# Output biases of a mixture of experts entered once through the turned route weights, and a softmax of two written with tanh

## The diff under test

In MoE 1, the four bias rows are no longer loaded with the experts; all four come in one tile `be2` with the constants. `leave` loses the bias matmul of each token tile. Instead, after `leave(0)`, TensorE turns `comb` (two transposes), ScalarE copies the result to `combT` ahead of the activations of expert 2, TensorE multiplies it with `be2` after `leave(1)` (one product of 4 rows for each token tile), and VectorE adds the product to `xres` in one wide operation after the add of expert 1. In the route, the exponential of the second softmax becomes a tanh of half the difference, with the GELU's table loaded ahead of it, and two VectorE steps follow where four did. In MoE 0, only the semaphore of the last route step changes.

```diff
@@ route_steps: exps
         act.activation(pr[:, :, 0:experts], lg[:, :, 0:experts], ACT.Exp).then_inc(expd, 1)
         if softmax_of_top:
+            act.preload_act_table_set("gelu_and_others")
             act.wait_ge(chain, 6 + 2 * NT + 1)
-            act.activation(w[:, 1, :], w[:, 0, :], ACT.Exp).then_inc(two_exp, 1)
+            act.activation(w[:, 1, :], w[:, 0, :], ACT.Tanh, scale=0.5).then_inc(top_tanh, 1)
@@ route_steps: weights
             step(dve.tensor_tensor(w[:, 0, :], top[:, :, 1], top[:, :, 0], ALU.subtract))
-            dve.wait_ge(two_exp, 1)
-            step(dve.tensor_scalar(mx[:, :], w[:, 1, :], 1.0, None, ALU.add))
-            step(dve.reciprocal(mx[:, :], mx[:, :]))
-            step(dve.tensor_scalar(w[:, 0, :], mx[:, :], scale, None, ALU.mult))
-            step(dve.tensor_tensor(w[:, 1, :], w[:, 1, :], w[:, 0, :], ALU.mult))
+            dve.wait_ge(top_tanh, 1)
+            step(dve.tensor_scalar(w[:, 0, :], w[:, 1, :], -0.5 * scale, 0.5 * scale, ALU.mult, ALU.add))
+            step(dve.tensor_scalar(w[:, 1, :], w[:, 1, :], 0.5 * scale, 0.5 * scale, ALU.mult, ALU.add))
...
-        step(dve.tensor_tensor(comb[:, :, :], comb[:, :, :], hot[:, :, :], ALU.add))
+        dve.tensor_tensor(comb[:, :, :], comb[:, :, :], hot[:, :, :], ALU.add).then_inc(comb_done, 1)
+        dve.wait_ge(comb_done, 1)
@@ load_expert
-    if not glu:
-        sp.dma_start(slot["bias"][0:1, :], W["b_dn"][e:e + 1, :]).then_inc(slot["landed"].sem, 16)
@@ expert_phase: tensor
                 for f in range(FT):
-                    ins = pe.matmul(o, hid[e % 2][:, f, t * P:(t + 1) * P], w_dn[s][:, f, :], start=(f == 0), stop=(glu and f == FT - 1))
-                if not glu:
-                    ins = pe.matmul(o, K["onerow"], b_dn[s][0:1, :], start=False, stop=True)
+                    ins = pe.matmul(o, hid[e % 2][:, f, t * P:(t + 1) * P], w_dn[s][:, f, :], start=(f == 0), stop=(f == FT - 1))
             ins.then_inc(s_dn.sem, 1)
+
+        def turn_weights():
+            pe.wait_ge(comb_done, 1)
+            for t in range(NT):
+                ins = pe.transpose(bank[7][0:E8, t * P:(t + 1) * P], comb[:, t, :], K["ident"])
+            ins.then_inc(s_ct.sem, 1)
+
+        def biases():
+            pe.wait_ge(*s_ctc.at(0, 1))
+            for t in range(NT):
+                ins = pe.matmul(bank[6][:, t * D:(t + 1) * D], combT[0:experts, t * P:(t + 1) * P], K["be2"][0:experts, :], start=True, stop=True)
+            ins.then_inc(s_bias.sem, 1)
...
                 if e >= 1 and f == 1:
                     leave(e - 1)
+                    if not glu and e == 1:
+                        turn_weights()
+                    if not glu and e == 2:
+                        biases()
@@ expert_phase: scalar
-        else:
-            act.preload_act_table_set("gelu_and_others")
         for e in range(experts):
+            if not glu and e == 2:
+                act.wait_ge(*s_ct.at(0, 1))
+                act.copy(combT[:, :], bank[7][0:E8, 0:NT * P]).then_inc(s_ctc.sem, 1)
@@ expert_phase: vector
             if e >= 1:
                 add(e - 1)
+            if not glu and e == 2:
+                dve.wait_ge(*s_bias.at(0, 1))
+                dve.wait_ge(*s_add.at(e - 1, NT))
+                dve.tensor_tensor(xres[:, :, :], xres[:, :, :], bank[6][:, 0:NT * D].rearrange("p (t d) -> p t d", t=NT), ALU.add).then_inc(s_biased.sem, 1)
+                dve.wait_ge(*s_biased.at(0, 1))
```

More of the change, by code:

```diff
@@ L1042, in route_steps @@
     w = sb("w", [P, 2, NT])
-    logits_done, chain, expd, two_exp = sem("logits"), sem("chain"), sem("exp"), sem("exp2")
+    logits_done, chain, expd, top_tanh, comb_done = sem("logits"), sem("chain"), sem("exp"), sem("tanh"), sem("weights")
     L = bank[7][:, 0:NT * experts].rearrange("p (t e) -> p t e", e=experts)
@@ L1102, in weights @@
             step(dve.tensor_tensor(d[:, :, :], d[:, :, :], wide(w[:, i, :], E8), ALU.mult))
-        step(dve.tensor_tensor(comb[:, :, :], comb[:, :, :], hot[:, :, :], ALU.add))
-    return logits, exps, weights
+        dve.tensor_tensor(comb[:, :, :], comb[:, :, :], hot[:, :, :], ALU.add).then_inc(comb_done, 1)
+        dve.wait_ge(comb_done, 1)
+    return logits, exps, weights, comb_done
 def expert_slot(nc, alloc, semaphore, name, s, F, glu):
     return {"in": alloc(f"{name}_w_in{s}", [P, 2 if glu else 1, 2, F]), "down": alloc(f"{name}_w_down{s}", [P, F // P, D]),
-            "bias": None if glu else alloc(f"{name}_b_down{s}", [1, D]), "landed": Signal(semaphore(f"{name}_landed{s}"), 48)}
+            "landed": Signal(semaphore(f"{name}_landed{s}"), 48 if glu else 32)}
 def load_expert(sp, W, slot, e, glu):
@@ L1138, in expert_phase @@
     slots = slots + [expert_slot(nc, lambda n, shape: ctx.enter_context(nc.sbuf_tensor(n, shape, F32)), lambda n: new_semaphore(nc, T, n), name, i, F, glu) for i in range(early, SLOTS)]
-    w_in, w_dn, b_dn, landed = ([slot[k] for slot in slots] for k in ("in", "down", "bias", "landed"))
-    logits, exps, weights = route
+    w_in, w_dn, landed = ([slot[k] for slot in slots] for k in ("in", "down", "landed"))
+    logits, exps, weights, comb_done = route
     th = [sb(f"th{s}", [P, TB]) for s in range(2)]
@@ L1147, in expert_phase @@
     s_add = signal("added", NT)
+    if not glu:
+        combT = sb("combT", [E8, NT * P])
+        s_ct, s_ctc, s_bias, s_biased = (signal(m, 1) for m in ("weights_turned", "weights_kept", "biases", "biases_added"))
     block = ctx.enter_context(nc.Block())
@@ L1168, in enter @@
             if f == 0:
-                pe.wait_ge(*landed[s].at(e // SLOTS, 48))
+                pe.wait_ge(*landed[s].at(e // SLOTS, 48 if glu else 32))
             if i >= IN:
@@ L1700, in two_layers @@
         K["gqa_qkv"], K["gqa_out"] = sb("gqa_qkv", [P, 2, 384]), sb("gqa_out", [P, 2, D])
-        K["be1"] = sb("be1", [P, E1, F1 // P])
+        K["be1"], K["be2"] = sb("be1", [P, E1, F1 // P]), sb("be2", [E1, D])
         bo = T["bo"] = sb("bo", [P, D])
@@ L1711, in two_layers @@
                   (K["gqa_out"][:, :, :], W["out_kernel"].rearrange("(k p) e -> p k e", p=P)),
-                  (K["be1"][:, :, :], W["be1"])] + [(K[m][:, :], W[m]) for m in ("bq", "bk", "bv")]
+                  (K["be1"][:, :, :], W["be1"]), (K["be2"][:, :], W["be2"])] + [(K[m][:, :], W[m]) for m in ("bq", "bk", "bv")]
         for name, a, w in (("q_kernel", 0, 256), ("k_kernel", 256, 64), ("v_kernel", 320, 64)):
@@ L1716, in two_layers @@
         W0 = {"gate": W["moe0_gate"], "up": W["moe0_up"], "down": W["moe0_down"]}
-        W1 = {"up": W["we1"], "down": W["we2"], "b_dn": W["be2"]}
+        W1 = {"up": W["we1"], "down": W["we2"]}
         moe0_slots = [expert_slot(nc, sb, nc.alloc_semaphore, "moe0", i, F0, True) for i in range(2)]
```

## What the kernel has to compute

```python
def _moe(h, w_gate, we1, be1, we2, be2):
    x = h.reshape(-1, d)                      # 256 tokens x 256
    raw = jax.nn.softmax(x @ w_gate, axis=-1) # E = 4 experts
    top_vals, top_idx = jax.lax.top_k(raw, TOP_K)   # TOP_K = 2
    w = jax.nn.softmax(top_vals, axis=-1)
    comb = jnp.zeros((t, E), x.dtype).at[jnp.arange(t)[:, None], top_idx].add(w)
    hmid = jax.nn.gelu(jnp.einsum('td,edi->tei', x, we1) + be1[None], approximate=False)
    eout = jnp.einsum('tei,eid->ted', hmid, we2) + be2[None]
    out = jnp.einsum('te,ted->td', comb, eout)
    return out.reshape(b, s, d)
```

## Where the time went without the edit

| | |
|---|---|
| time, median of 3 runs | 581.92 us (579.66, 581.92, 601.97) |
| the profiled execution's own time | 580.49 us |
| its span on the slowest core (core 2) | 578.7 us |
| spans of the 8 cores | 566.8 to 578.7 us |
| TensorE (PE) busy over the span | 500.3 us, 86% |
| PE busy in 549.70 to 555.50 us (start of MoE 1) | 4.58 of 5.80 us |
| PE busy in 555.50 to 565.80 us | 10.25 of 10.30 us |
| granted TensorE clock in 549.70 to 565.80 us | 1.00 |
| lowest of the span's 40 slices, granted clock in tenths | 7 (slice 31), 5 (slice 28) |
| the four loads of a bias row | issued at 416.2 to 421.6 us |

### Its profile

How to read it: one execution, slowest core, us unless ns; L and a number is a source line. 1 busy time by engine, 2 the same in 40 slices (tenths; PEclk the granted TensorE clock), 3 DMA queues, 4 the chain that set the end, 5 groups by cost and what they waited for, 6 DMA issues and landing times. The chain is left out here.

```text
span 578.7 us, 15080 instructions; the slowest of 8 cores (566.8 to 578.7 us)
## 1 busy us (share of the span) xinstructions
PE 500.3 (86%) x6082; PEld 377.6 (65%) x6082; DVE 332.0 (57%) x907; ACT 229.8 (40%) x570; POOL 135.8 (23%) x240
## 2 busy tenths in 40 slices
PE   6659897998989899987979999989969688888895
PEld 4547675766667666664648888864337577777563
DVE  1577888688888888984033222223125677766232
ACT  1636565473847464742222111113532223322421
POOL 1243544235262625351000000001003222222000
PEclk9958899899999999998989999999979899999998
DMA  6720202011020200043006533006950000000000
GB/s 156 227 98 4 84 3 100 6 29 75 3 104 2 102 3 22 3 127 114 1 2 218 200 127 109 1 0 224 316 186 2 0 2 0 2 1 1 0 2 18
DMA packets 24077, 38.70 MB, mean 67 GB/s; under 512 B 4420, under 2 KB 17480, under 8 KB 22344
## 3 DMA queue, kind: packets, MB, share of 16 engines
q1 hardware_dynamic: 24008, 37.73, 20.1%
HBM read 37.46 MB, written 0.26 MB: 65 GB/s over the span
## 5 line engine op out<-in xcount | busy, mean ns | idle before, releaser
L252 POOL TENSOR_TENSOR KQ<-KQ,tot 128x128 f32<-128x128 f32 (+1 forms) x112 | 60.1, 553 | 96.6 <-PE psum L361 72.1
L324 PE MATMUL psum<-xT,w_proj 128*128 128x256 f32 x256 | 67.5, 405 | 4.0 <-DMA w_proj<-in_Wqkvg 4.0
L1174 PE MATMUL psum<-xT,moe_w_in 128*128 128x256 f32 x288 | 64.3, 380 | 0.0
L813 DVE TENSOR_TENSOR KQP<-KQP,tot 128x256 f32<-128x256 f32 x96 | 52.3, 583 | 17.1 <-issue 14.1
L1174 PEld LDWEIGHTS psum<-xT,moe_w_in 128*128 128x128 f32 x288 | 54.4, 190 | 7.9 <-issue 0.7
L59 PE MATMUL psum<-table 128*128 128x384 f32 x122 | 49.3, 534 | 8.3 <-PEq L52 5.7
L324 PEld LDWEIGHTS psum<-xT,w_proj 128*128 128x128 f32 x256 | 47.4, 196 | 11.6 <-issue 4.7
L361 PE MATMUL psum<-KQP,KQ 128*32 128x32 f32 (+2 forms) x1472 | 38.7, 215 | 11.2 <-DVE KQP L813 4.3
L361 PEld LDWEIGHTS psum<-KQP,KQ 128*32 128x32 f32 (+1 forms) x1472 | 29.3, 119 | 29.2 <-DVE near L846 11.5
L1236 DVE TENSOR_TENSOR moe_hid<-moe_th,psum 128x256 f32<-128x256 f32 x32 | 13.4, 421 | 57.9 <-ACT moe_th L1212 57.9
L1576 POOL TENSOR_TENSOR mha_qk<-mha_turned,mha_crossed 128x256 f32<-128x256 f32 x32 | 23.2, 725 | 72.9 <-DVE mha_crossed L1633 72.9
(11 more groups left out here) (281 smaller groups left out, 986.9 us busy)
## 6 DMA issues: line engine op xcount, KB each, us to landing
w_proj<-in_Wqkvg SPq DMA_DIRECT2D x7, 1024.0 KB, 5.8
moe_w_in<-in_moe_gate SPq DMA_DIRECT2D x8, 512.0 KB, 4.5
moe_w_in<-in_moe_up SPq DMA_DIRECT2D x8, 512.0 KB, 6.0
moe_w_down<-in_moe_down SPq DMA_DIRECT2D x8, 512.0 KB, 6.2
w_out<-in_Wo SPq DMA_DIRECT2D x8, 256.0 KB, 3.7
mha_wq<-in_wq SPq DMA_DIRECT2D x1, 2048.0 KB, 9.5
mha_wk<-in_wk SPq DMA_DIRECT2D x1, 2048.0 KB, 15.8
mha_wv<-in_wv SPq DMA_DIRECT2D x1, 2048.0 KB, 22.2
```

The lines of the kernel that those rows point to most:

```text
L252: pool.tensor_tensor(k, k, by, ALU.mult).then_inc(s_kr.sem, 1)
L324: ins = pe.matmul(head(bk, e), w_proj[n % 2][:, m, k, e * P:(e + 1) * P], xT[:, k, :], start=(k == 0), stop=(k == 1))
L813: dve.tensor_tensor(kq, kq, by, ALU.mult).then_inc(s_kq.sem, 1)
L1174: ins = pe.matmul(bank[i % IN][:, m * TB:(m + 1) * TB], w_in[s][:, m, k, f * P:(f + 1) * P], xT[:, k, :], start=(k == 0), stop=(k == 1))
```

## Forecast, written ahead of the run

TensorE was taken to set the second MoE's pace; 6.1 + 1.1 - 1.3 - 0.6 = 5.3 us less gave 576.6 from the median 581.92, 575.2 from the profiled 580.49; forecast 576.0 us, 573.0 to 579.5 in 8 of 10 cases.

## Timing with the edit

The kernel after takes 579.08 us in the median of 20 runs, the kernel before 584.58 us in the median of 20. That is faster, by less than 2%.

A forecast was written before the change was run, and what follows sets the result against it.

The forecast's parts named there:

- the bias pairs: TensorE's stream in the second MoE: each pair of bias matmuls costs about 0.77 us; eight pairs go, 6.1 us less.
- the table load: Before the second MoE's first GELU: the 1.28 us load is over before the tanh's input is there, 1.1 us less.
- the transposes: Added on TensorE in the second MoE: two transposes, 0.6 us more, estimated from the pair of bias matmuls.
- the new bias products: Added on TensorE in the second MoE: four small matmuls in two pairs with one pause around them, about 1.3 us more.
- The pair costs more than its columns: TensorE's stream in the second MoE: a pair of bias matmuls, about 0.77 us, includes a pause of the stream on each side.
- Copy, wide add and semaphores: On ScalarE and VectorE, which idle in the steady part of the second MoE: no time added to the sum.
- The throttle as the way to the other side: Second MoE: denser stream runs at 0.7 clock, 7 or 8 us more, near 584 us; slower by over 2% had chance 0.03.

## Afterwards

### Why the prediction was right, and where its terms were off

The prediction said 576.0 us, 573.0 to 579.5, faster by less than 2%. Measured were a median of 579.08 us and a ratio of 0.989, which is about 6.4 us less (4.7 to 8.1), where its sum had 5.3. It holds in its direction and its mechanism, and the sum lies in the measured interval. That the absolute time lies in the range is in part luck: it is 0.4 us inside the upper end, and the kernel before itself went from 581.92 us in three runs to 584.58 us in twenty. Of its four terms, the bias pairs were priced too low, the table load too low on some cores and far too high on the others, the transposes too high, and the new bias products nearly right.

The main cause: TensorE sets the pace of the second MoE, and the eight bias pairs of one row each, with the pauses around them, left its stream. The stage here is the second MoE from its first VectorE step to the end of its last scaled add. With this part alone it took 18.7 us on a core with full clock, where it took 23.6 us before and 17.3 us after the whole change: 4.9 of 6.3 us. The other 1.4 us came from the GELU's table load, which the tanh allows to start earlier: with that part alone the stage took 22.2 us.

- *A bias pair costs 0.77 us, eight of them 6.1 us.* It was about 0.81. From the first output product to the last one's end the kernel went from 17.00 to 12.00 us; the new work on TensorE takes 1.24 + 0.22 us, so 6.46 us left. The step was mis-sized because it priced a full matmul at 0.229 us, from a step of eight that began right behind a bias pair and still had 0.1 us of its pause in it; eight without such a neighbour take 1.73 us, 0.216 each.
- *The pair costs more than its columns, since the stream pauses on each side.* Right, and shown: with the bias spread over 128 rows, so that its product had the form of its neighbours, the pair took 0.43 us in place of 0.82 and the stage 20.7 us in place of 23.6.
- *The new bias products cost 1.3 us, the transposes 0.6 us.* The bias products, 4 rows each, took 1.24 us. The two transposes took 0.22 us of the stream: they were priced with the pause of the bias pair, but their products have the same 128 rows as the matmuls around them, and the rows show no pause there.
- *The hidden table load gives 1.1 us.* On a core with full clock the first output product came 1.31 us sooner and the stage was 1.4 us shorter with this part alone: TensorE's wait of 1.14 us before that product went, and the next product now starts (552.86) 0.17 us ahead of the modelled end of the one before it (549.33 + 3.70). With the load put back behind the wait, all else as after, the stage took 18.57 us in place of 17.30, so it is the load's place and not the shorter chain of VectorE steps. But the term was taken from one core. On others the first 16 input matmuls take 5.39 us instead of 3.70, TensorE ends later than the GELU table does, and the early load gives nothing: 23.89 us with it alone, 23.9 without. That step of the prediction failed for these cores: it gave one core's wait to all.
- *Copy, wide add and semaphores cost nothing.* Right: the copy of the turned weights is done 3.0 us before its reader starts (555.37 and 558.36 us), and the wide add ends at 560.21 us, 3 us before the next add starts.
- *The throttle as the way to the other side.* It did not come from the denser stream: the granted clock is 1.00 from the first output product to the last. The slices with the lowest clock lie in earlier stages: on the page of the kernel before they are the 3rd of the 40 (0.5) and the 30th (0.7), and not, as its table above has it, the 28th and the 31st.

On a core with full clock all errors of size go the same way (0.36, 0.2, 0.06 and 0.38 us), and the 5.3 us of the sum became 6.3. On the others the 1.1 us of the table that did not come nearly cancelled them, and it became 4.9. That the sum lies between the two is luck in this sense, as it had neither the cores apart nor the sizes right.

### What to carry to other kernels

Price a small matmul in a stream by start to start against a step without it, not by its columns or its record: products of 1 or 4 rows among products of 128 rows cost a pause of about 0.19 us at each change, nearly the 0.216 us of one matmul instruction of this stream. Take such products out, gather them in one place, or give them the full row count. Here the last alone took 2.9 us off the stage, and the first two together 4.9. A table load gives back only as much as the wait that ends with it, on each core by itself: look at cores of both clocks ahead of counting it.

### What the runs showed of the hardware that was not expected

At the start of MoE 1 some cores lose the full clock and others do not, in one and the same execution. Windows of the kernel after, core 4 (a slow start), of the same form as above:

```profile
536.00:537.00 1.00, 0.94 (x9) 0.97 (x9) 0.07 (x1) 0.00 (x0) 0.95 (x1) 1.00 0.00 0
537.00:540.40 3.40, 3.40 (x10) 2.73 (x10) 2.21 (x16) 2.21 (x5) 0.31 (x1) 0.57 0.01 2
540.40:541.40 1.00, 1.00 (x5) 0.82 (x4) 0.77 (x5) 0.33 (x1) 0.00 (x0) 0.76 0.00 0
```

And core 3 of the same execution, at the same place of the program:

```profile
548.40:549.40 1.00, 0.96 (x9) 0.99 (x9) 0.07 (x1) 0.00 (x0) 0.98 (x1) 1.00 0.00 0
549.40:552.80 3.40, 3.40 (x17) 2.92 (x17) 2.23 (x16) 2.53 (x6) 0.29 (x1) 1.00 0.01 2
```

Core 4 ran 10 matmuls in the 3.4 us in which core 3 ran 17, at a mean granted clock of 0.57, for the most part at the lower level of 1.2 GHz. TensorE had done the same on both ahead of it: 2.96 us busy in the four from 530.0 and 0.91 in the two from 534.0 on core 4, 2.95 in the four from 542.4 and 0.89 in the two from 546.4 on core 3, all at a granted clock of 1.00. Three of eight cores lost the clock so in the profiled execution before and four of eight after. Before, it cost the stage 0.3 us (23.9 against 23.6), since the wait for the GELU table covered most of it; after, it costs 1.69 us (18.99 against 17.30), the 1.69 us by which the 16 input matmuls are longer (5.39 against 3.70). Timeline of core 4 of the kernel after, TensorE's rows and then ScalarE's:

```profile
536.95 5.39 PE L1176 MATMUL psum<-xT,moe_w_in 128*128 128x256 f32 x16
542.17 1.89 PE L1187 MATMUL psum<-moe_w_down,moe_hid 128*128 128x256 f32 x8
...
539.49 0.46 ACT L1233 ACTIVATE moe_hid<-psum,be 128x256 f32<-128x256 f32 x1
540.25 0.47 ACT L1233 ACTIVATE moe_hid<-psum,be 128x256 f32<-128x256 f32 x1 [0.31 <-PE psum L1176]
```

The second GELU waits for TensorE here, not for the table. The wait for the table had covered the slower clock; with the wait gone, the clock at the start of the stage is what a core's time there hangs on. What decides which core keeps the clock was not tried.
